# A pre-norm attention and grouped-FFN layer on eight cores: first loads and transposes in another order, group-term pairs earlier among the output tiles

## The diff under test

Four edits. SyncE issues the cosine and sine tables later, one quarter behind each of x4, x7, x10 and x13. GpSimd issues Wv when x2 has landed (before: x1), the first slice of Wk when Wv has landed, the other three behind x4, x5 and x6 (before: all at once), and Wq when x11 has landed (before: x10). In a step TensorE does its V tile, K rotation and K unit ahead of the transposes (before: transposes first); ScalarE does a V eviction first and the next-but-one block's 1/std last; the factor -mean/std moves from VectorE to ScalarE. In the FFN a pair stands behind output tiles 0, 4, 8, ..., 28 in place of 3, 7, 11, ..., 31.

```diff
 sync_program
-            if tt % 3 == 2 and tt < 12:
-                c = tt // 3
+            if tt % 3 == 1 and tt >= 4:
+                c = tt // 3 - 1
 gpsimd_program
-        gp.wait_ge(x_ld[1], 16)
+        gp.wait_ge(x_ld[2], 16)
         for k in range(2):
             gp.dma_start(out=WV[k], in_=dr["Wv"][k]).then_inc(wv_ld, 16)
         for kv in range(4):
+            if kv == 0:
+                gp.wait_ge(wv_ld, 32)
+            else:
+                gp.wait_ge(x_ld[kv - 1], 32)
             gp.dma_start(out=WK[:, kv, :, :], in_=dr["Wk"][kv]).then_inc(wk_ld[kv], 16)
...
-        gp.wait_ge(x_ld[2], 48)
+        gp.wait_ge(x_ld[3], 48)
 tensor_program
         for s in range(21):
-            if s < 16:
-                x_transpose(s)
             if 3 <= s < 19:
                 v_tile(s - 3)
             if 5 <= s < 20:
                 k_rotate(s - 5)
             if 4 <= s < 20:
                 k_unit(s - 4)
+            if s < 16:
+                x_transpose(s)
 tensor_program and vector_program, output tiles
-                    if g + 1 < G and k % 4 == 3:
+                    if g + 1 < G and k % 4 == 0:
                         xg_pair(g + 1, k // 4)
 vector_program
-        def x_nmr(tt):
-            ve.wait_ge(ln_rstd, tt + 1)
-            if tt >= 4:
-                ve.wait_ge(x_normed, tt - 3)
-            ve.tensor_scalar(out=nmr1(tt), in0=mv1(tt, 0), scalar1=rstd1(tt), scalar2=-1.0,
-                             op0=ALU.mult, op1=ALU.mult).then_inc(ln_nmr, 1)
+            ve.wait_ge(x_mv, tt + 1)
+            ve.tensor_scalar(out=nmean1(tt), in0=mv1(tt, 0), scalar1=-1.0, scalar2=None,
+                             op0=ALU.mult).then_inc(x_neg, 1)
...
-            if s + 2 < 16:
-                x_nmr(s + 2)
 scalar_program, x_rstd
             se.activation(rstd1(tt), rstd1(tt), AF.Exp, scale=-0.5).then_inc(ln_rstd, 1)
+            se.wait_ge(ln_rstd, tt + 1)
+            se.wait_ge(x_neg, tt + 1)
+            se.activation(nmr1(tt), nmean1(tt), AF.Identity, scale=rstd1(tt)).then_inc(ln_nmr, 1)
 scalar_program, steps
         for s in range(19):
-            if s + 2 < 16:
-                x_rstd(s + 2)
+            if s >= 4:
+                v_evict(s - 4)
             if s + 1 < 16:
                 x_normalise(s + 1)
             if s < 16:
                 xln_evict(s)
-            if s >= 3:
-                v_evict(s - 3)
+            if s + 2 < 16:
+                x_rstd(s + 2)
+        v_evict(15)
```

More of the change, by code:

```diff
@@ L277, in nmr1, with nmean1 @@
         return scr(12 + tt % 4)
+    def nmean1(tt):
+        return scr(16 + tt % 4)
     XLN3 = XLN.rearrange("p (hh q) -> p hh q", q=2048)
@@ L304, in build @@
     out_st = sem("out_st")
-    x_stat = sem("x_stat"); x_mv = sem("x_mv")
+    x_stat = sem("x_stat"); x_mv = sem("x_mv"); x_neg = sem("x_neg")
     ln_ln = sem("ln_ln"); ln_rstd = sem("ln_rstd"); ln_nmr = sem("ln_nmr")
@@ L774, in vector_program @@
         x_stats(0)
-        x_nmr(0)
         x_stats(1)
-        x_nmr(1)
         x_stats(2)
         for s in range(21):
-            if s + 2 < 16:
-                x_nmr(s + 2)
             if s >= 5 and s % 4 == 1 and s < 20:
```

## The computation

```python
x = x + attn(layernorm(x))      # B=4, T=2048, D=2048; 16 heads, 4 kv heads, RoPE, causal + ALiBi
x = x + ffn(layernorm(x))       # top-8 router over 64 experts in G=8 groups
# attn: q = x@Wq; k = x@Wk; v = x@Wv; rope(q, k); softmax(q@k.T*scale + alibi + mask) @ v @ Wo
# ffn, per group g of 8, I = 1408 = 11*128:
xg = x[:, None, :] + einsum('ngi,ghi->ngh', soft, mask_up_w)     # the "group term"
g  = einsum('ngh,gih->ngi', xg, gate_proj_w)
u  = einsum('ngh,gih->ngi', xg, up_proj_w)
d  = einsum('ngi,ghi->ngh', silu(g) * u, down_proj_w)
y  = einsum('ng,ngh->nh', scalar, d)
```

## Baseline

| what | value |
|---|---|
| median of 3 runs | 2615.8 us (2612.55 to 2628.46) |
| profiled execution: its own time / span of its slowest core (core 2) | 2615.08 us / 2613.3 us |
| spans of the eight cores | 2601.8 to 2613.3 us |
| mean granted TensorE clock, core 2 | 0.986 |
| busy share: TensorE, VectorE, ScalarE, GpSimd | 93%, 29%, 14%, 3% |
| chain that ended last: TensorE, VectorE, issue, DMA, ScalarE | 88%, 6%, 3%, 2%, 1% |
| of that chain, gate/up matmuls (L700) / output matmuls (L718) | 47% / 23% |

### One profiled run, no edit

The page is one execution under the profiler, slowest core; times in us unless marked ns, Lnnn a source line. Parts: engine busy times, 40 slices in busy tenths (PEclk is TensorE's granted clock), DMA queues, the critical chain, the costliest instruction groups (busy, mean ns, idle before and its releaser), DMA issues.

```text
span 2613.3 us, 32115 instructions; the slowest of 8 cores (2601.8 to 2613.3 us)
## 1 busy us (share of the span) xinstructions
PE 2440.3 (93%) x13172; PEld 1189.2 (46%) x13172; DVE 751.8 (29%) x1117; ACT 365.6 (14%) x450; POOL 81.9 (3%) x159
## 2 busy tenths in 40 slices
PE   1998888798699999999999999999999999999999
PEld 1545556545534444444444444444444444444444
DVE  3643433335520330042015003301410240042013
ACT  3624445303300000000000000000000000000000
POOL 0000000000000000000000000000000000000000
PEclk9999999999899999999999999999999999999999
DMA  8401111551264334434433443344434434333415
GB/s 215 152 9 26 33 28 27 99 125 49 44 107 81 71 68 79 81 61 77 81 65 73 88 81 66 71 81 70 78 71 71 77 70 80 69 74 74 74 44 156
DMA packets 35423, 198.96 MB, mean 76 GB/s; under 512 B 4754, under 2 KB 5010, under 8 KB 17042
## 3 DMA queue, kind: packets, MB, share of 16 engines
q0 software_dynamic: 21440, 160.44, 34.3%
q1 hardware_dynamic: 13842, 36.48, 4.3%
HBM read 348.95 MB, written 8.39 MB: 137 GB/s over the span
## 4 chain that ended last, share of the span: by engine, by line
PE 88%; DVE 6%; issue 3%; DMA 2%; ACT 1%; DVEq 0%; ACTq 0%; SPq 0%
PE PS L700 47%; PE PS L718 23%; PE PS L491 4%; PE PS L600 3%; DMA AR<-x_perm 2%; PE PS L456 2%; PE PS L468 2%; PE PS L529 2%; PE PS L517 2%; DVE AR L1005 1%; PE PS L676 1%; DVE AR L812 1%; DVE AR L804 1%; PE PS L614 1%; PE PS L445 0%
## 5 line engine op out<-in xcount | busy, mean ns | idle before, releaser
L700 PE MATMUL PS<-AR 128*128 128x512 bf16 x5632 | 1228.3, 381 | 21.8 <-DVE AR L1005 21.8
L700 PEld LDWEIGHTS PS<-AR 128*128 128x128 bf16 x5632 | 552.3, 98 | 694.6 <-issue 39.6
L718 PE MATMUL PS<-AR 128*128 128x512 bf16 x2816 | 618.9, 379 | 3.5 <-DVE AR L1018 3.5
L1018 DVE TENSOR_TENSOR AR<-PS,AR 128x1024 bf16<-128x1024 f32 x88 | 107.8, 1225 | 1123.9 <-ACT AR L1149 1123.9
L718 PEld LDWEIGHTS PS<-AR 128*128 128x128 bf16 x2816 | 270.9, 98 | 337.2 <-issue 18.3
L1149 ACT ACTIVATE AR<-PS 128x1024 bf16<-128x1024 f32 x88 | 90.0, 1023 | 1702.0 <-PE PS L700 1702.0
L1030 DVE SCALAR_TENSOR_TENSOR AR<-PS,AR 128x512 f32<-128x512 f32 x256 | 191.8, 749 | 323.0 <-PE PS L718 323.0
L1084 ACT ACTIVATE AR<-PS,AR 128x896 bf16<-128x896 f32 (+7 forms) x196 | 149.0, 784 | 169.1 <-PE PS L517 160.7
L1005 DVE TENSOR_TENSOR AR<-PS,AR 128x1024 bf16<-128x1024 f32 x128 | 150.2, 1215 | 6.8 <-PE PS L676 6.8
L491 PE MATMUL PS<-AR 128*128 128x512 bf16 x512 | 134.4, 388 | 15.0 <-DVE AR L840 7.5
L600 PE MATMUL PS<-AR 128*128 128x512 bf16 x512 | 115.2, 386 | 6.0 <-DVE AR L868 4.9
(11 more groups left out here) (90 smaller groups left out, 751.9 us busy)
## 6 DMA issues: line engine op xcount, KB each, us to landing
AR<-wgu POOLq DMA_DIRECT2D x88, 1024.0 KB, 8.2
AR<-wdn POOLq DMA_DIRECT2D x32, 1408.0 KB, 10.3
AR<-x_perm SPq DMA_DIRECT2D x16, 1024.0 KB, 7.2
AR<-Wq POOLq DMA_DIRECT2D x16, 512.0 KB, 5.2
AR<-Wo POOLq DMA_DIRECT2D x4, 2048.0 KB, 18.6
AR<-x_perm SPq DMA_DIRECT2D x32, 256.0 KB, 3.0
out<-AR SPq DMA_DIRECT2D x32, 256.0 KB, 2.5
AR<-Wv POOLq DMA_DIRECT2D x2, 1024.0 KB, 18.0
```

Source lines behind the costliest of these rows:

```text
L700: ins = nc.tensor.matmul(ps[:, tc * 512:(tc + 1) * 512], GU[n % 3][:, w, hh, :], XG[:, hh * 1024 + tc * 512: hh * 1024 + tc * 512 + 512], ...
L718: ins = nc.tensor.matmul(BANK[4 + k % 4], APR[:, it * 1024 + tt * 128: it * 1024 + tt * 128 + 128], DN[m % 2][:, it, :], start=(it == 0), ...
L1018: ve.tensor_tensor(out=APR[:, cols], in0=psU, in1=APR[:, cols], op=ALU.mult).then_inc(apr_done, 1)
```

## Measured

New time over old: 0.9848, so faster.

The changed kernel takes 2575.84 us against 2614.25 us before: ratio 0.9848, 95% interval 0.9819 to 0.9877, so 1.2 to 1.8% faster. The profiled execution took 2575.37 us, its slowest core (now core 3) spans 2573.7 us.

The account below looks back on a forecast made before the run. The prediction took TensorE, busy 93% of the span, to bound the kernel: 2615.8 us less 16 us at the start and 19 us at the group boundaries gives 2581 us, range 2567 to 2600.

Parts of the forecast that it names:

- 16 us for the start: First stage: the first V tile no longer needs x3 or x4 and starts 22 us earlier, some 6 us lost again.
- 19 us for the group boundaries: FFN: with the last pair behind tile 28, three more output tiles cover its additions and the gate tiles' wait goes.
- seven are boundaries; 7/8 of it is 19 us: FFN: gate tiles wait for the last XG additions 8 times, 21.8 us in all; the seven at boundaries give 19 us.
- some 6 us back: First stage: part of the 22 us is lost where the first K units wait for their Wk slice or x4.
- from there this stage runs on TensorE without holes: First stage: after the first V tile, at 61.2 us before the change, TensorE has no holes, so starting earlier shortens the kernel.
- The wait for Wk that the prediction named: First stage: the first K units wait for their slice of Wk, counted within the some 6 us back.
- The way to a slower time: Start: Wk slices land as slowly as x4 (36 us), losing some 50 us against 19 won: about 2647 us; slower 0.04.

## Review

### Why the prediction was right in its total, and wrong in its two terms

The time, 2575.8 us against 2581 predicted, came out by two errors that nearly cancelled: 16 us for the start and 19 us for the group boundaries were forecast, 8.0 and 30.2 us were measured. That the total fits is luck; both mechanisms were there, and both sizes were off.

**The main cause is the group boundary.** Before, the last pair of additions for the next group's XG stood behind the last output tile, so the next gate tile waited 3.0 us at each of seven boundaries, 21.0 us in all; moved three output tiles earlier, the additions are covered and that wait is gone (21.8 to 0.8 us, the rest being the first group's). With this edit alone the kernel took 0.9878 of the time before, about 32 us less, and the FFN 29.8 us less: about four fifths of the whole change. The prediction had this mechanism right.

**The term that was too small is "seven are boundaries; 7/8 of it is 19 us".** First, the eighth wait is not like the others: it is 0.8 us, so the seven are worth 21.0 us. Second, and more, the gap cost more than its own length: behind 38 of the 56 gaps of the eight cores the granted clock was 0.50, the lower of its two levels (1.2 of 2.4 GHz), and 9 matmuls ran in 3 us where 16 run at full clock. That is another 9.2 us, and the prediction did not look at the clock behind the waits it counted. When the pairs were moved only so far that 0.5 us of each wait was left, the FFN was 4.7 us slower than with the change and the clock fell behind no boundary; so the loss comes with the long gap, not with any wait at that place. The Trainium skill, on the page "TensorE: Matmul & The Clock Gate", section "HAM oscillation — how this bites in real kernels", describes the same cost: waits between bursts of matmuls throttle TensorE again, and each next burst starts cold. This trace agrees, with a clock of 0.50 behind gaps of 2.9 to 3.0 us, though not behind each: 18 of 56 kept 1.00.

**The term that was too large is "some 6 us back".** The first V tile did come at 38.7 us (mean of the cores; 39 predicted, 60.7 before), for the reason given: it no longer stands behind the transposes of x3 and the statistics of x4, only behind Wv. But the stage ended 8.0 us earlier, not 16: 14.0 us were lost again, where 6 were allowed for. The step that failed is "from there this stage runs on TensorE without holes": that was so before (1.4 us idle between the first V tile and the end of the stage, mean of the cores), and with the change it is 11.1 us. The wait for Wk that the prediction named is 3.0 us of it. The larger loss it did not name. Block x8 took 28 to 37 us to land; VectorE met its statistics between the halves of K's rotary embedding, and K's second rotation waited for VectorE, 7.0 us on the slowest core, with a half-speed K unit behind it (4.5 us in place of 3.45). Over the cores K's rotations wait 7.9 us in place of 1.2, and 6.4 us of the stage run at half speed, which costs half of it, 3.2 us. The last 1.1 us of the 14.0 is no wait: the first V tile has only changed places with x3's transposes, which now stand behind it. With the statistics moved behind the second half and one step later, and nothing else changed, the long wait went and the stage ended another 9.1 us earlier.

**The start's edits work against each other.** With the pairs in their new place in all four kernels, the stage ended at 186.8 us with neither the new steps nor the new loads, 182.2 us with the new steps alone, 175.1 us with the new loads alone and 179.9 us with both. With the old loads VectorE never waited for x8: it came to it after it had landed, since TensorE had itself been held up by the late x4. With the new loads VectorE stands at x8, 4.4 to 7.2 us with the old steps and 7.3 to 11.0 us with the new, which bring TensorE sooner to the point where it needs VectorE. So K's rotations wait 7.9 us (mean of the cores) against 1.9 us with the old steps. That is not the whole of the 4.8 us between the two: the new steps also wait 3.0 us for Wk and do x3's transposes after the first V tile, while the old ones do them before Wv is there; and the old steps wait 5.7 us for ScalarE ahead of transposes, which the new ones don't. Which of the three edits in the new steps (TensorE's order, ScalarE's order, the factor moved to ScalarE) does this was not tried one by one.

**Why x8 is late** is shown in part. With the change it is issued at 34 to 40 us, while Wv's end and Wk are on their way, and takes 28 to 37 us; before, it was issued at 60 to 64 us, when Wk had landed, and took 5 to 8 us. Either way it lands at about the same time, 66 to 72 us: the earlier issue bought nothing. In the same way x4 took 34 to 37 us beside all of Wk before. The Trainium skill says on the page "DMA: Bandwidth & Descriptors", section "Issuing engines are not separate DMA queues", that transfers started by different engines run on the same 16 engines and interleave. That fits: the DMA share was 1.02 from 60 to 70 us of the changed kernel. That the weights are what delays x8 is argued; no run left them out to settle it.

**The way to a slower time** was that Wk's slices starve the first K units for some 50 us. The wait for Wk was 2.7 us on the slowest core; the slow transfer was that of x8.

### What to carry to other kernels

Price a gap of TensorE by what stands behind it, too: read the granted clock and count the matmuls in the microseconds after the wait, for here 21.0 us of idle time cost 30.2 us. A piece of work that a later stage waits for belongs a few tiles ahead of the boundary, so that other tiles cover it; one tile (2.4 us) was not quite enough for 3.1 us of additions. When an engine starts sooner, look for the transfer that it now overtakes, and keep the wait for that transfer out of the program order of the engine that others are waiting for.

### What the runs showed of the hardware

- With gaps of 2.9 to 3.0 us TensorE's granted clock was 0.50 behind 38 of 56 boundaries; with gaps of 0.5 us behind none of 56.
- A busy share of 1.00 at half clock looks like one at full clock: 9 and 16 matmuls in 3 us, both "3.00 busy".
- The first V tile took 5.6 us in both kernels (from 61.0 us before, from 41.7 us after), soon after a long idle stretch of TensorE; a K unit later in the stage took 3.45 us with as many matmuls.
- The same 1 MB block, x8, took 5 to 8 us to land when it was issued behind the weights (60 to 64 us) and 28 to 37 us when it was issued among them (34 to 40 us); it landed at 66 to 72 us both times.
